# Loading one image through two DMA queues, with the weights behind it

**Profile.** One profiled execution on the slowest core, in us unless ns is written; L12 is line 12 of the kernel. 1 busy time (PEld: TensorE's weight loads), 2 busy tenths in 40 slices (PEclk: granted clock), 3 DMA queues, 4 the chain that ended last, 5 costly groups with the idle time before them and its releaser, 6 DMA issues.

```text
span 324.8 us, 6901 instructions; the slowest of 8 cores (322.7 to 324.8 us)
## 1 busy us (share of the span) xinstructions
PE 260.1 (80%) x3112; PEld 125.3 (39%) x3112; DVE 167.9 (52%) x243; ACT 178.6 (55%) x167; POOL 1.8 (1%) x6
## 2 busy tenths in 40 slices
PE   0200002899999999999999999999999999999971
PEld 0000002733334444444444444444445544444451
DVE  0677979803333555555555554444444444555464
ACT  1300000077777677676777667776777777677720
POOL 0100000000000000000000000000000000000000
PEclk9999999999999999999999999999999999999999
DMA  7999999700000144495176118522851392149127
GB/s 163 306 350 326 342 327 304 251 2 0 2 0 2 67 126 135 128 243 216 67 159 231 67 74 211 215 86 69 193 199 65 82 261 115 65 97 293 70 87 302
DMA packets 12125, 51.13 MB, mean 157 GB/s; under 512 B 1344, under 2 KB 1344, under 8 KB 10176
## 3 DMA queue, kind: packets, MB, share of 16 engines
q1 hardware_dynamic: 11952, 50.34, 49.4%
q10 hardware_dynamic: 144, 0.36, 0.5%
HBM read 33.91 MB, written 16.78 MB: 156 GB/s over the span
## 4 chain that ended last, share of the span: by engine, by line
PE 75%; DMA 18%; ACT 3%; DVE 1%; issue 1%; DVEq 0%; SPq 0%
PE yps L366 33%; PE hps L354 33%; DMA image<-x 18%; PE zps L387 7%; PE hps L398 2%; ACT hid L216 1%; ACT ysb L226 1%; DVE image L305 1%; DVE image L297 1%; PE hps L387 0%; ACT ysb L230 0%; DVEq L83 0%; DVE image L308 0%; SPq L167 0%; DVEq L302 0%
## 5 line engine op out<-in xcount | busy, mean ns | idle before, releaser
L216 ACT ACTIVATE hid<-hps,small 128x1024 f32<-128x1024 f32 x128 | 142.6, 1115 | 120.6 <-PE hps L354 120.6
L366 PE MATMUL yps<-hid,small 64*64 64x512 f32 x1024 | 136.2, 590 | 2.5 <-ACT ysb L226 2.5
L354 PE MATMUL hps<-image,small 64*64 64x512 f32 x1024 | 136.3, 589 | 0.4 <-ACT hid L216 0.4
L297 DVE STREAM_TRANSPOSE image<-ysb 128x512 f32<-128x512 f32 x64 | 62.5, 1050 | 132.8 <-ACT ysb L226 130.3
L366 PEld LDWEIGHTS yps<-hid,small 64*64 64x64 f32 x1024 | 43.0, 132 | 70.4 <-issue 69.6
L354 PEld LDWEIGHTS hps<-image,small 64*64 64x64 f32 x1024 | 44.1, 133 | 50.8 <-issue 48.2
L318 DVE BATCH_NORM_STATS2 stats<-image 128x6 f32<-128x512 f32 x64 | 39.4, 680 | 16.7 <-DMA image<-x 16.7
L398 PE MATMUL hps<-wconv 128*64 128x128 f32 x38 | 8.6, 423 | 41.7 <-DMA image<-x 41.7
L387 PEld LDWEIGHTS zps<-image,wconv 64*64 64x64 f32 x928 | 29.5, 133 | 13.8 <-issue 13.8
L226 ACT ACTIVATE ysb<-yps,small 128x1024 f32<-128x1024 f32 x31 | 34.3, 1107 | 0.1
L387 PE MATMUL zps<-image,wconv 64*64 64x128 f32 x928 | 31.4, 269 | 0.0
(11 more groups left out here) (26 smaller groups left out, 12.1 us busy)
## 6 DMA issues: line engine op xcount, KB each, us to landing
image<-x SPq DMA_DIRECT2D x15, 1024.0 KB, 12.5
image<-xo SPq DMA_DIRECT2D x24, 512.0 KB, 9.9
out<-image SPq DMA_DIRECT2D x23, 512.0 KB, 3.8
sums<-xo SPq DMA_DIRECT2D x8, 512.0 KB, 9.5
out<-sums SPq DMA_DIRECT2D x8, 512.0 KB, 4.1
image<-x SPq DMA_DIRECT2D x1, 512.0 KB, 12.1
image<-x SPq DMA_DIRECT2D x2, 256.0 KB, 8.5
out<-image SPq DMA_DIRECT2D x2, 256.0 KB, 3.8
```

The costliest lines, as they stand in the source:

```text
L216: nc.scalar.activation(hid[:, u % KEPT], hps[:, u % 2], ACT.Gelu, bias=b1[:, u % SETS:u % SETS + 1]).then_inc(gelu_done, 1)
L297: V.transpose(turned(TWO * j + a), ysb[:, j % 2, a]).then_inc(transposed, 1)
L354: last = T.matmul(hps[there, u % 2, i], w1[own, s * C:(s + 1) * C], image[own, TWO * j + a], start=True, stop=True)
L366: last = T.matmul(yps[own, h], w2[there, s], hid[there, u % KEPT, i], start=s == 0, stop=s == SETS - 1)
```

**Timings so far.**

| what | value |
|---|---|
| time, median of 3 runs | 324.66 us (324.32 to 352.21) |
| profiled execution | 326.7 us, span of its slowest core 324.8 us |
| TensorE matmuls (PE) | 260.1 us, 80% of the span |
| ScalarE (ACT) | 178.6 us, 55% |
| VectorE (DVE) | 167.9 us, 52% |
| chain that ended last | PE 75%, DMA 18%, ACT 3% |
| x by SyncE's queue | 15 pieces of 1024 KB, one of 512 KB, two of 256 KB |
| small inputs by ScalarE's queue | 348.5 KB in one transfer |
| HBM | 33.91 MB read, 16.78 MB written |

**Reference program.**

```python
def _gn(v, G=32, eps=1e-5):
    g = v.reshape(B_, G, C_ // G, H_, W_)
    m = jnp.mean(g, axis=(2, 3, 4), keepdims=True)
    s = jnp.var(g, axis=(2, 3, 4), keepdims=True)
    return ((g - m) / jnp.sqrt(s + eps)).reshape(v.shape)

h = jnp.einsum('bchw,oc->bohw', _gn(x), w1) + b1[None, :, None, None]
h = jax.nn.gelu(h, approximate=False)
y = jnp.einsum('bchw,oc->bohw', h, w2) + b2[None, :, None, None]
y = y.reshape(b, c, H // P, P, W // P, P).transpose(0, 2, 4, 3, 5, 1)   # P = 4
yf = jnp.fft.rfft2(y, axes=(3, 4), norm='ortho') * (cweight[..., 0] + 1j * cweight[..., 1])
y = jnp.fft.irfft2(yf, s=(P, P), axes=(3, 4), norm='ortho')
out = x + y.transpose(0, 5, 1, 3, 2, 4).reshape(b, c, H, W)
# x: (8, 64, 256, 256) float32, w1: (256, 64), w2: (64, 256), cweight: (4, 3, 64, 2)
```

**Patch.** Pieces of x with an even number are issued by SyncE, those with an odd number by ScalarE, with eight in flight instead of four. The table of small inputs is put in another order and loaded in two parts: 185 of its 697 columns (biases, selections, filter inputs) behind piece 1 on ScalarE's queue, and the 512 columns of W1 and W2 behind the last odd piece of x on the same queue. ScalarE issues pieces 11 to 17 and the weights only after it has written the filter matrices. SyncE issues the first loads of xo only once the mean is there. TensorE waits for the weights ahead of its first real product.

```diff
--- before.py
+++ after.py
@@ -36,7 +36,8 @@
 STAT = 6
 FREQS = PATCH * (PATCH // 2 + 1) * 2 * 2
 SEL = CH * 2
-PARTS = (HID, SETS * C, SETS, 1, SEL, CL, P, POS)
+PARTS = (SETS, 1, SEL, CL, P, POS, HID, SETS * C)
+FEW = sum(PARTS[:-2])
 TRIPLE = 3
 HALF_CHUNK = STAT // TRIPLE
 MARKS = (32, 48)
@@ -49,7 +50,8 @@
 AHEAD = 2
 LAG = 2
 KEPT = 4
-IN_FLIGHT = 4
+IN_FLIGHT = 8
+QUEUES = 2
 
 
 def filter_tables():
@@ -112,7 +114,7 @@
         spare = sb("spare", [P, 1])
 
         ends = [sum(PARTS[:n + 1]) for n in range(len(PARTS))]
-        w1, w2, b1, b2, sel, cw, alpha, beta = (small[:, e - n:e] for e, n in zip(ends, PARTS))
+        b1, b2, sel, cw, alpha, beta, w1, w2 = (small[:, e - n:e] for e, n in zip(ends, PARTS))
         w2 = w2.rearrange("p (s c) -> p s c", s=SETS)
         cw, alpha, beta = (t[0:CH * FREQS] for t in (cw, alpha, beta))
 
@@ -120,7 +122,8 @@
         yps = ps("yps", [P, TWO, CW])
         zps = ps("zps", [P, NI, CW])
 
-        small_in = sem("small_in")
+        few_in = sem("few_in")
+        weights_in = sem("weights_in")
         x_in = [sem(f"x_in{n}") for n in range(IN_FLIGHT)]
         xo_in = [sem(f"xo_in{n}") for n in range(SUMS)]
         x_out = [sem(f"x_out{n}") for n in range(SUMS)]
@@ -140,6 +143,10 @@
         z_ready = sem("z_ready")
         z_added = sem("z_added")
 
+        def piece_of(piece):
+            first, chunks = LOADS[piece]
+            return slice(first, first + chunks)
+
         def turned(c):
 
             return image[:, c].rearrange("p (l b) -> p b l", b=BLK)
@@ -162,19 +169,18 @@
         @block.sync
         def _(sp):
             def load(piece):
-                first, chunks = LOADS[piece]
-                of = slice(first, first + chunks)
+                of = piece_of(piece)
                 sp.dma_start(image[:, of], x[:, of]).then_inc(x_in[piece % IN_FLIGHT], 16)
 
             def load_sums(n):
                 sp.dma_start(sum_of(n), xo[:, n]).then_inc(xo_in[n % SUMS], 16)
 
-            for piece in range(IN_FLIGHT):
+            for piece in range(0, len(LOADS), QUEUES):
+                if piece >= IN_FLIGHT:
+
+                    sp.wait_ge(x_in[piece % IN_FLIGHT], 16 * (piece // IN_FLIGHT))
                 load(piece)
-            for piece in range(IN_FLIGHT, len(LOADS)):
-
-                sp.wait_ge(x_in[piece % IN_FLIGHT], 16 * (piece // IN_FLIGHT))
-                load(piece)
+            sp.wait_ge(nmean_ready, 1)
             for n in range(GROUPS):
                 load_sums(n)
             for n in range(LAST):
@@ -199,7 +205,7 @@
         @block.gpsimd
         def _(pool):
 
-            pool.wait_ge(small_in, 16)
+            pool.wait_ge(few_in, 16)
             nc.gpsimd.tensor_tensor(scaled[:], cw.unsqueeze(2).broadcast_to([CH * FREQS, CL, POS]),
                                     beta.unsqueeze(1).broadcast_to([CH * FREQS, CL, POS]),
                                     ALU.mult).then_inc(scaled_ready, 1)
@@ -230,18 +236,34 @@
                         nc.scalar.activation(ysb[:, j % 2, a], yps[:, a], ACT.Identity,
                                              bias=b2[:, 0:1]).then_inc(ycopied, 1)
 
-            act.dma_start(small[:], smalls).then_inc(small_in, 16)
+            def load(piece):
+                if piece >= IN_FLIGHT:
+
+                    act.wait_ge(x_in[piece % IN_FLIGHT], 16 * (piece // IN_FLIGHT))
+                of = piece_of(piece)
+                act.dma_start(image[:, of], x[:, of]).then_inc(x_in[piece % IN_FLIGHT], 16)
+
+            load(1)
+            act.dma_start(small[:, :FEW], smalls[:, :FEW]).then_inc(few_in, 16)
+            for piece in range(1 + QUEUES, IN_FLIGHT, QUEUES):
+                load(piece)
 
             act.wait_ge(nhalf_ready, 1)
             nc.scalar.activation(spare[:], nhalf[:], ACT.Gelu)
 
-            act.wait_ge(small_in, 16)
+            for piece in range(IN_FLIGHT + 1, IN_FLIGHT + 1 + QUEUES, QUEUES):
+                load(piece)
+
+            act.wait_ge(few_in, 16)
             act.wait_ge(taps_ready, 1)
             taps = zps[:, 0].rearrange("p (l o) -> p l o", o=POS)
             places = wconv[:].rearrange("p l (a o q) -> p a q l o", a=CH, o=POS)
             for n in range(SEL):
                 last = nc.scalar.activation(places[:, n // 2, n % 2], taps, ACT.Copy, scale=sel[:, n:n + 1])
             last.then_inc(wconv_ready, 1)
+            for piece in range(IN_FLIGHT + 1 + QUEUES, len(LOADS), QUEUES):
+                load(piece)
+            act.dma_start(small[:, FEW:], smalls[:, FEW:]).then_inc(weights_in, 16)
 
             for u in range(LAG):
                 gelu(u)
@@ -388,7 +410,7 @@
                                         wconv[i * C:(i + 1) * C, l], channel(b, l, i), start=True, stop=True)
                 last.then_inc(z_ready, 1)
 
-            pe.wait_ge(small_in, 16)
+            pe.wait_ge(few_in, 16)
             pe.wait_ge(scaled_ready, 1)
             T.matmul(zps[:, 0], alpha, scaled[:].rearrange("p l o -> p (l o)"),
                      start=True, stop=True).then_inc(taps_ready, 1)
@@ -409,6 +431,8 @@
 
             pe.wait_ge(nmean_ready, 1)
             idle(WARM[2])
+
+            pe.wait_ge(weights_in, 16)
             for u in range(LAG):
                 mm1(u)
             for u in range(LAG, COUPLES * SETS + LAG):
@@ -433,14 +457,14 @@
     alphas, betas = filter_tables()
     by_freq = np.asarray(L0_conv_cweight).reshape(PATCH, PATCH // 2 + 1, CH, CL, 2).transpose(2, 0, 1, 4, 3)
     small = [
-        np.concatenate([w1t] * NI),
-        np.concatenate([np.asarray(L0_conv_w2).T.reshape(SETS, C, C).transpose(1, 0, 2).reshape(C, SETS * C)] * NI),
         np.concatenate([np.asarray(L0_conv_b1).reshape(SETS, C).T] * NI),
         np.concatenate([np.asarray(L0_conv_b2)] * NI)[:, None],
         selections(),
         np.repeat(by_freq.reshape(CH * FREQS // 2, CL), 2, axis=0),
         alphas,
         betas,
+        np.concatenate([w1t] * NI),
+        np.concatenate([np.asarray(L0_conv_w2).T.reshape(SETS, C, C).transpose(1, 0, 2).reshape(C, SETS * C)] * NI),
     ]
     smalls = np.zeros((P, sum(PARTS)), np.float32)
     for n, a in enumerate(small):
```

**Predicted.** It took the kernel as bound by TensorE from about 64 us on, with only the first real matmul shifting: -3.0 - 0.5 + about 2.3 = -1.2 us, so 323.5 us, range 319.5 to 326.5.

**Outcome.** Slower: a run takes 9.8% more time than it did.

The changed kernel takes 356.3 us (median of 4 executions, 356.04 to 356.88): slower by 9.8%, ratio 1.0983 with a 95% interval of 1.0956 to 1.1009. All four executions of the changed kernel had a mean granted TensorE clock of 0.896 to 0.912 on every core, and the ratio sets them against the two executions of the kernel before that took 324.66 and 324.32 us (its profiled one, 326.7 us, shows 0.989 to 0.998), while its other two in the same measurement took 352.21 and 351.73 us.

What follows compares the result with a forecast made beforehand.

Steps and rivals of the forecast that it cites:

- nothing changes in the compute stage: From about 64 us on: the kernel is bound by TensorE and none of that work changes.
- only the start of the first real matmul moves: End of the load of x: the change is worth the shift of that matmul from 63.99 us, -1.2 us.
- The gain from moving xo: Load of x: 0.70 MB of xo no longer go ahead of the last x, 2.2 us at 324 GB/s.
- The loss from the two queues: End of the load: pieces land in pairs, statistics end later; 3.1 us if shared evenly, about 2.3 us in the sum.
- eight chunks left behind the last large piece: VectorE after piece 14 lands, some 0.7 us before the load's end: eight chunks at 0.62 us, 4.9 us.
- 3.0 us of gain: Load of x: the last x lands earlier, 2.2 us from xo and 0.8 us from W1 and W2 leaving the front.
- 0.5 us of rate: Load of x: -0.5 us in the sum; the slow stretch from 5 to 10 us may improve by up to 1 us.
- the sum: Shift of the first real matmul: -3.0 - 0.5 + about 2.3 = -1.2 us, giving 323.5 us.
- the weights behind x hold up nothing: End of the load: W1 and W2 land about with the last x, ahead of the normalisation, so delay nothing.
- the second queue brings hardly any rate: Load of x: transfer engines already busy at 324 to 351 GB/s, so two queues should not raise the rate much.

**Why the prediction was wrong.**

**The main cause: the granted clock in the compute stage.** The forecast was no change, 323.5 us, on the ground that nothing changes in the compute stage and only the start of the first real matmul moves. That step failed. In the profiled execution TensorE is granted 0.81 of its full clock (2.4 GHz) from about 71 to about 234 us on the slowest core, for 161 to 163 us on each of the eight, and 1.00 after that under the same work; the other three executions have mean clocks of 0.898 to 0.912 on every core, the profiled one 0.896 to 0.912. If TensorE were busy all the time, 163 us at 0.81 would lose an estimated 163 x 0.19 = 31 us. From the first real product to the end the slowest core took 324.8 - 63.99 = 260.8 us before and 354.5 - 64.42 = 290.1 us after: 29.3 us of the 29.7 us by which the two spans differ.

**How far that clock is the change's doing.** It depends on the chip. Where the result was measured, two of the kernel before's four executions took 352 us too, 1.2% less than the changed kernel. On one chip the changed kernel, run again, kept a mean clock of 0.979 or more on every core in 6 executions and took 329.1 us beside 326.65 us (ratio 1.0076, 1.0054 to 1.0098). On another the kernel before itself had mean clocks of 0.89 to 0.94, and took 356.6 us. On a third the changed kernel had the lower clock in 4 of 4 executions on both dies, 355.6 us, and with four pieces in flight instead of eight in 5 of 5; the kernel before took 325 to 328 us in 3 of 13 there and lost clock in the ten others, but only on cores of the first die: its second die stayed at 0.99 or more in 13 of 13, and in 10 of 10 with eight pieces in flight on its one queue. There the change makes the difference, shown by the second die. It was not shown which part of it: TensorE's pause before the mean and the late loads of xo (the second copy of x) were each tried alone only on the chip where every kernel has the lower clock. On the first die neither is needed for it, since the kernel before, which has no pause above 1.5 us in its profile and loads xo early, lost clock there too.

The Trainium skill bears on this: "TensorE: Matmul & The Clock Gate", in Part 1 under "Seeing it yourself", tells of a peak-current limiter that takes a whole die to 13/16 of the clock once three of its cores run dense matmuls, and holds it while the load lasts. The level agrees, 0.81. The rest only partly: the kernel before ran eight busy cores at 0.99 to 1.00, single pairs of cores lost clock while the other pair of their die kept it (0.907 and 0.908 beside 0.990 and 0.995), and the clock came back at 234 us in the middle of the load. By these runs the lower clock is no certainty for a kernel that keeps eight TensorEs busy: whether it came depended on the chip and, on the second die of one chip, on which of the two kernels ran.

**The gain from moving xo** was put at 2.2 us, on the ground that 0.70 MB of xo go ahead of the last x and that VectorE's statistics end right behind it. In the changed kernel x does land earlier (14 GB/s are left from 55 to 60 us, where x ended at 58.58 us before), but the last x had not set the mean: VectorE was still at the statistics of the pieces before, with eight chunks to do behind its last wait (of the 64 chunks of x) on five of eight cores and four on the others. The first real product, forecast 1.2 us earlier, starts 0.43 us later on the slowest core and 1.2 us later in the median of the cores (63.80 against 62.59 us). With only the late xo put into the kernel before, the mean came at 59.2 us, against 59.4 us on the same chip with xo behind x and only TensorE's idle products cut: 0.2 us.

**The loss from the two queues** was seen, but it was looked for at the end of the load, as eight chunks left behind the last large piece, and put at 2.3 us against 3.0 us of gain and 0.5 us of rate. With two queues the mean came at 60.9 us with xo behind x and at 61.2 us with xo late, on the chip where one queue had it at 59.4 and 59.2: 1.5 and 2.0 us later. Most of this is there from the first piece on: VectorE's first chunk starts at 10.8 and 10.4 us instead of 9.1 and 9.0, 1.8 and 1.4 us later, and it then goes through 12 chunks, three pieces, without a wait, as the pieces load side by side. As VectorE has 41 to 42 us of work from the first chunk to the last in each of these traces besides its waits for x, a late start comes out at the end. The 20 chunks that it works off without a wait for x at the end, 60.10 - 46.74 = 13.4 us in the profiled execution, follow from that late start. On one other chip eight in flight on one queue had the first chunk at 8.8 us and the mean at 59.6; two queues with four in flight 10.8 and 60.1; two queues with eight 10.9 and 61.0. So the first piece came 2.0 us later with the second queue and no later with the depth, and with two queues the depth of eight put the mean off by another 0.9 us. Each of these figures is the median of the cores of one profiled execution.

**The half clock at the start** was not in the sum. With TensorE idle for 3.79 us before the mean the granted clock fell to 0.50, 1.2 GHz, and the way from the first real product to the first one of the second matrix took 68.69 - 64.42 = 4.27 us, against 67.22 - 63.99 = 3.23 us before, 1.04 us more. With seven more idle products before the mean and xo early, the core of the same number took 68.17 - 64.94 = 3.23 us again, as did five others; two still took 4.3 us.

With the 1.5 to 2.0 us of the later mean this adds up to an estimate of 2.5 to 3.0 us for the change at full clock, from different chips; 2.45 us were measured (329.1 against 326.65 us).

**What held:** the weights behind x hold up nothing, the first real product waits for no transfer; and the second queue brings hardly any rate: 337 GB/s from 10 to 50 us against 331 before, on core 7. The Trainium skill says so in "DMA: Bandwidth & Descriptors", "Issuing engines are not separate DMA queues": transfers issued from several engines run on the same 16 DMA engines, and only issue time is saved. The trace agrees, 1.8% apart.

**What to carry to other kernels.**

When a stage ends with an engine that works through what is loaded, add up its work and its waits: here VectorE's 41 to 42 us of statistics began when the first piece landed, so a second queue that made that piece late cost more than the earlier end of the load brought. Ask also which piece that engine waits for last: putting off the 2.10 MB of xo behind it was worth 0.2 us here. A kernel that keeps eight TensorEs busy can have a price that no sum of durations shows: look at the granted clock of every core, on every die, before a difference is put down to the code, and compare on the same chip. A change at the start of such a kernel should be measured on several chips.

**What was not expected of the hardware.**

- The three chips granted the same kernel different clocks: about 0.90 (second die) and 0.93 (first) on one, above 0.98 in 10 of 11 executions on another, and on a third losses on the first die alone in 10 of 13 executions (of the kernel before).
- The shape differs too: one stretch of some 163 us, or many short ones (0.81 from 70 to 75 us, 0.99 from 90 to 110, 0.81 from 110 to 115).
- A core can lose clock to 0.81 without a half clock of its own before it. Core 7 of the form with two queues and four pieces in flight took 3.22 us from its first real product to the first one of the second matrix, as at full clock, and was at 0.81 from 70 to 80 us.
- A clock of 1.00 in a row ahead of the long stage can be wrong. Two of the eight cores of the changed kernel (2 and 5) show 1.00 until the fall to 0.81. But from the first real product to the first one of the second matrix core 2 took 68.02 - 63.80 = 4.22 us, as core 4, whose rows show 0.50 there (67.94 - 63.81 = 4.13 us), and core 5 took 3.64 us, as core 3, whose rows show 0.50 for part of it (3.52 us); the kernel before took 3.23 us. The first 24 real products, core 2 and then core 4:

```profile
63.80 4.38 PE L376 MATMUL hps<-image,small 64*64 64x512 f32 x24
```

```profile
63.81 4.31 PE L376 MATMUL hps<-image,small 64*64 64x512 f32 x24
```
